# Graph layer on one core: counts packed to 106 columns a place, one add a place, 16 gathered places in place of 18

## The edit

A place's product is now 106 columns wide instead of 120. The first set's counts stay at column 0; those of the three later sets are written by ScalarE at columns loaded from a table, at the place where their first destination stands, over the end of the set before. What the last tile of a set counts for the destination that opens the next set is counted once more in that next set, by a one-column-a-block matmul with the previous set's row one-hot (`xhot`); that needs a fourth `rhot` buffer. ScalarE zeroes the last 16 columns of each count buffer (the strip) before a place. The matmul that zeroed part of a bank ahead of each of the 12 bank fills of a place is kept for the last set's three; in the others the first count matmul starts the bank, and the four banks are zeroed once before the first place. The edge sums are turned by a selection matrix which VectorE makes for each place, and added to the accumulator in one add of 2x106 elements instead of four of 2x30; their base registers are loaded at four points instead of 18. TensorE's column offsets for the next place are loaded ahead of the edge sums, not behind them. 16 places are gathered and 51 counted, where it was 18 and 49. The setup has some 17 more small VectorE operations, among them three more checks of the packing.

```diff
-    WC = QS * WS
+    WP = 106
+    CMIN, CMAX = 60, WP - WS
...
-    kinds = "CCCGCCCGCCG" * 6 + "C" + "P"
+    kinds = "CCCG" * 16 + "CCC" + "P"
...
+    RRING, SRING = HRING + 1, 4
...
-        picked = ident[:, :].rearrange("p (s w) -> p s w", w=EW)[:, :, 0:WS]
...
+        def bases_of(g):
+            return places[32 * g:32 * g + 1, PQ * QT:PQ * QT + min(PQ, NPOS - g * PQ)]
+
+        def columns_of(i):
+            g, t = i // PQ, PQ * (QT + 1) + i % PQ * (QS - 1)
+            return places[32 * g:32 * g + 1, t:t + QS - 1]
...
+                        at_col = nc.values_load_multi_w_load_instructions(columns_of(i), engines=(ACT_ENGINE,), min_val=0, max_val=CMAX)[1]
                         if n >= 2:
                             ac.wait_ge(prod_done, n - 1)
+                        nc.scalar.activation(cnt[n % 2][:, :, CMIN + WS:WP], zero_h[:, :].unsqueeze(1).to_broadcast([P, NBLK, WP - CMIN - WS]),
+                                             ACT.Copy).then_inc(strip_done, 1)
                         for s in range(QS):
                             for j in range(AB):
                                 u = (n * QS + s) * AB + j
                                 a = min(AR, NBLK - j * AR)
                                 ac.wait_ge(bank_full, u + 1)
-                                nc.scalar.activation(cnt[n % 2][:, j * AR:j * AR + a, s * WS:(s + 1) * WS],
+                                to = slice(0, WS) if s == 0 else bass.ds(at_col[s - 1], WS)
+                                if s:
+                                    ac.wait_ge(cnt_done, u - AB + 1)
+                                    ac.wait_ge(strip_done, n + 1)
+                                nc.scalar.activation(cnt[n % 2][:, j * AR:j * AR + a, to],
                                                      bank[u % NBANK][:, 0:a * WS].rearrange("p (a w) -> p a w", a=a), ACT.Copy).then_inc(cnt_done, 1)
...
+            sfv = bt[:, 0:FULL].rearrange("p (i t) -> p i t", t=ST)[:, :, 0:1].rearrange("p (i s) o -> p i (s o)", s=QS)
+            cols = chk[:, 0:NSET].rearrange("p (i s) -> p i s", s=QS)
+            nc.vector.memset(selc[:, NQUAD:NPOS], -1.0)
+            link(nc.vector.tensor_tensor(cols, sfv, sfv[:, :, 0:1].to_broadcast([P, NQUAD, QS]), ALU.subtract))
             for g in range(4):
                 mine = places[32 * g:32 * g + 1]
                 lo, hi = g * PQ * QT, min(NT, (g + 1) * PQ * QT)
-                first, end = g * PQ * QS, min(NSET + 1, (g + 1) * PQ * QS)
+                first, end = g * PQ, min(NPOS, (g + 1) * PQ)
+                last = min(end, NQUAD)
...
+                rows = slice(32 * g, 32 * g + 32)
+                nc.vector.tensor_scalar(selc[rows, 0:NQUAD].rearrange("p (i o) -> p i o", o=1), cols[rows, :, g:g + 1], pcol[rows, :], float(-32 * g), ALU.add, ALU.add)
+            link(nc.vector.tensor_copy(selc[0:32, NQUAD:NPOS], pcol[0:32, :]))
+            nc.vector.tensor_reduce(ext[:, 8:9], cols[:, :, QS - 1:QS], axis=AX.XY, op=ALU.max)
+            link(nc.vector.tensor_reduce(ext[:, 9:10], cols[:, :, QS - 1:QS], axis=AX.XY, op=ALU.min))
...
+            nc.vector.tensor_tensor(xkey[:, :], key[:, 0:FULL].rearrange("p (i t) -> p i t", t=ST)[:, :, ST - 1],
+                                    chk[:, 0:FULL].rearrange("p (i t) -> p i t", t=ST)[:, :, ST - 1], ALU.subtract)
+            nc.vector.tensor_reduce(ext[:, 6:7], chk[:, 0:FULL].rearrange("p (i t) -> p i t", t=ST)[:, :, ST - 1:ST], axis=AX.XY, op=ALU.max)
...
-                    sets = sets_of(i)
-                    if i % PQ % BQ == 0:
-                        loaded = nc.values_load_multi_w_load_instructions(bases_of(i), engines=(DVE_ENGINE,), min_val=0, max_val=N - 1)[1]
-                        bases.update((QS * i + n, v) for n, v in enumerate(loaded))
+                    if i % PQ == 0:
+                        loaded = nc.values_load_multi_w_load_instructions(bases_of(i // PQ), engines=(DVE_ENGINE,), min_val=0, max_val=N - 1)[1]
+                        bases.update((i + n, v) for n, v in enumerate(loaded))
                     ve.wait_ge(fold_done, units[unit_of[i]][-1] + 1)
                     ve.wait_ge(prod_done, unit_of[i] + 1)
-                    for s, _ in sets:
-                        a = acc[:, :, bass.ds(bases[QS * i + s], WS)]
-                        if QS * i + s:
-                            ve.wait_ge(acc_add, QS * i + s)
-                        last = nc.vector.tensor_tensor(a, a, folded[i][:, :, s * WS:(s + 1) * WS], ALU.add).then_inc(acc_add, 1)
-                    ve.wait_ge(acc_add, QS * i + len(sets))
+                    a = acc[:, :, bass.ds(bases[i], WP)]
+                    if i:
+                        ve.wait_ge(acc_add, i)
+                    nc.vector.tensor_tensor(a, a, folded[i], ALU.add).then_inc(acc_add, 1)
+                    ve.wait_ge(acc_add, i + 1)
...
+                def edge_sel(i):
+                    if i >= SRING:
+                        ve.wait_ge(fold_done, i - SRING + 1)
+                    nc.vector.tensor_scalar(sel[:, i % SRING, :], iota_b[:, 0:WP], selc[:, i:i + 1], None, ALU.is_equal).then_inc(sel_ready, 1)
+
                 def count_hots(i, s):
                     u = c_nth[i] * QS + s
                     if u >= HRING:
                         ve.wait_ge(bank_full, (u - HRING + 1) * AB)
+                    if s:
+                        nc.vector.tensor_scalar(xhot[:, u % HRING, :], xk[:, :], xkey[:, i * QS + s - 1:i * QS + s], None, ALU.is_equal)
                     for k in range(ST):
                         t = i * QT + s * ST + k
                         nc.vector.tensor_scalar(zhot[:, u % HRING, k, :], zk[:, :], key[:, t:t + 1], None, ALU.is_equal)
-                        last = nc.vector.tensor_scalar(rhot[:, u % HRING, k, :], zk[:, 0:P], row[:, t:t + 1], None, ALU.is_equal)
+                        last = nc.vector.tensor_scalar(rhot[:, u % RRING, k, :], zk[:, 0:P], row[:, t:t + 1], None, ALU.is_equal)
                     last.then_inc(hot_ready, 1)
...
+                        edge_sel(i)
...
-                        nc.tensor.matmul(o[:, :, COVER:WS], zero_b[:, :], zk[:, 0:AR * (WS - COVER)].rearrange("p (a w) -> p a w", a=AR),
-                                         start=True, stop=False, skip_group_check=True)
+                        if s == QS - 1:
+                            nc.tensor.matmul(o[:, :, COVER:WS], zero_b[:, :], zk[:, 0:AR * (WS - COVER)].rearrange("p (a w) -> p a w", a=AR),
+                                             start=True, stop=False, skip_group_check=True)
                         for k in range(ST):
-                            last = nc.tensor.matmul(o[:, :, 0:WT] if k == 0 else o[:, :, bass.ds(offs[s * ST + k], WT)], rhot[:, u % HRING, k, :],
+                            last = nc.tensor.matmul(o[:, :, 0:WT] if k == 0 else o[:, :, bass.ds(offs[s * ST + k], WT)], rhot[:, u % RRING, k, :],
                                                     zhot[:, u % HRING, k, j * AR * WT:(j + 1) * AR * WT].rearrange("p (a w) -> p a w", a=AR),
-                                                    start=False, stop=(k == ST - 1), skip_group_check=True)
+                                                    start=(k == 0 and s < QS - 1), stop=(k == ST - 1), skip_group_check=True)
+                            if k == 0 and s:
+                                nc.tensor.matmul(o[:, :, 0:1], rhot[:, (u - 1) % RRING, ST - 1, :],
+                                                 xhot[:, u % HRING, j * AR:(j + 1) * AR].rearrange("p (a w) -> p a w", w=1),
+                                                 start=False, stop=False, skip_group_check=True)
                             if k == ST - 1:
                                 last.then_inc(bank_full, 1)
...
-                    n = len(sets_of(i))
+                    te.wait_ge(sel_ready, i + 1)
                     for a, w in enumerate((rows[:, 0:D], rows[:, D:EC].to_broadcast([P, P]))):
-                        last = nc.tensor.matmul(folded[i][:, a, 0:n * WS].rearrange("p (s w) -> p s w", s=n), w, picked[:, 0:n, :],
+                        last = nc.tensor.matmul(folded[i][:, a, :], w, sel[:, i % SRING, :],
                                                 start=False, stop=True, skip_group_check=True)
                     last.then_inc(fold_done, 1)
...
+                offs = places_in(0)
+                for b in range(NBANK):
+                    for h in range(2):
+                        nc.tensor.matmul(bank[b][:, h * Q // 2:(h + 1) * Q // 2], zero_b[:, :], zk[:, 0:Q // 2], start=(h == 0), stop=True,
+                                         skip_group_check=True)
                 for u, unit in enumerate(units):
                     some = product(units[u - 1][0]) if u else lambda n: None
-                    offs = places_in(unit[0])
                     for s in range(QS):
                         count(unit[0], s, offs, some)
                         if u and s == 1:
```

(67 more changed lines are left out.)

## The program it belongs to

```python
h = jnp.maximum(_layernorm(x, axis=-1), 0.0)
m = node_feats[src] + edge_feats            # node_feats is h
summed = jax.ops.segment_sum(m, dst, num_segments=n)
deg = jax.ops.segment_sum(jnp.ones((m.shape[0],), dtype=m.dtype), dst, num_segments=n)
hv_new = summed / jnp.maximum(deg, 1.0)[:, None]
h = (1.0 + eps[0]) * node_feats + hv_new
h = h @ W1 + b1
h = jax.nn.relu(_batchnorm(h, gamma1, beta1))
h = h @ W2 + b2
h = jax.nn.relu(_batchnorm(h, gamma2, beta2))
return x + h
```

## Where the time went without the edit

| | before |
|---|---|
| median of 3 runs | 1079.6 us |
| profiled execution: time, span | 1072.31 us, 1070.4 us |
| PE busy, granted clock | 874.1 us (82%), 0.946 of full speed |
| DVE busy | 824.2 us (77%) |
| ACT busy | 443.2 us (41%) |
| POOL busy | 749.3 us (70%) |
| chain that ended last | PE 51%, DVE 24%, POOL 11%, issue 8% |
| gathers (POOL) | 432, mean 1610 ns |

### One profiled run, no edit

The page is one execution under the profiler, slowest core; times in us unless marked ns, Lnnn a source line. Parts: engine busy times, 40 slices in busy tenths (PEclk is TensorE's granted clock), DMA queues, the critical chain, the costliest instruction groups (busy, mean ns, idle before and its releaser), DMA issues.

```text
span 1070.4 us, 39435 instructions
## 1 busy us (share of the span) xinstructions
PE 874.1 (82%) x15164; PEld 820.4 (77%) x15164; DVE 824.2 (77%) x3165; ACT 443.2 (41%) x786; POOL 749.3 (70%) x471
## 2 busy tenths in 40 slices
PE   1203889978999889998989998999989898997886
PEld 0202888977999779988888988898989898987433
DVE  5898777777878586869787787788958886884666
ACT  0851334433444334444444444444434444441484
POOL 0363888888888888888888888888888888700400
PEclk9655999998999989999999999999999999999898
DMA  7053985866685767767695958777688686520403
GB/s 200 0 183 107 248 190 109 193 137 145 133 197 112 176 136 154 170 140 166 140 213 97 213 114 193 160 152 173 134 183 181 133 182 140 111 62 3 121 0 120
DMA packets 184210, 153.17 MB, mean 143 GB/s; under 512 B 10744, under 2 KB 144736, under 8 KB 183904
## 3 DMA queue, kind: packets, MB, share of 16 engines
q1 hardware_dynamic: 114932, 118.83, 39.2%
q0 software_dynamic: 62784, 28.60, 22.3%
q10 hardware_dynamic: 6316, 3.20, 1.1%
HBM read 142.49 MB, written 8.10 MB: 141 GB/s over the span
## 4 chain that ended last, share of the span: by engine, by line
PE 51%; DVE 24%; POOL 11%; issue 8%; DVEq 2%; DMA 2%; ACTq 1%; SPq 0%; ACT 0%
PE ps L775 23%; PE ps L729 13%; POOL stage L341 11%; DVE stage L582 7%; DVE rhot L583 5%; PE ps L751 4%; PE ps L726 3%; PE ps L761 2%; PE ps L823 2%; PE ps L845 2%; DVE acc L545 2%; DVE acc L563 2%; DVEq L555 2%; DVE dhot L572 1%; ACTq L378 1%
## 5 line engine op out<-in xcount | busy, mean ns | idle before, releaser
L341 POOL DMA_INDIRECT stage<-h_rows,gidx x432 | 695.4, 1610 | 140.9 <-issue 131.3
L729 PE MATMUL ps<-stage,rhot 128*128 128x119 f16 x3528 | 629.9, 229 | 1.7 <-issue 1.6
L582 DVE TENSOR_SCALAR stage<-zk,key 128x358 f16<-128x358 f16 x1176 | 415.6, 353 | 92.9 <-PE ps L729 87.6
L729 PEld LDWEIGHTS ps<-stage,rhot 128*128 128x128 f16 x3528 | 345.7, 98 | 5.6 <-issue 4.3
L775 PE MATMUL ps<-stage,hp 128*128 128x120 f16 x3675 | 328.6, 220 | 2.2 <-issue 2.2
L775 PE MATMUL ps<-cnt_b,hp 128*128 128x120 f16 x3528 | 319.4, 220 | 7.4 <-issue 7.4
L583 DVE TENSOR_SCALAR rhot<-zk,row 128x128 f16<-128x128 f16 x1176 | 297.9, 253 | 0.0
L775 PEld LDWEIGHTS ps<-stage,hp 128*128 128x128 bf16 x3675 | 290.6, 102 | 3.2 <-issue 2.8
L775 PEld LDWEIGHTS ps<-cnt_b,hp 128*128 128x128 bf16 x3528 | 281.3, 102 | 7.4 <-issue 7.0
L406 ACT ACTIVATE stage<-ps 128x510 f16<-128x510 f32 (+1 forms) x300 | 174.3, 581 | 230.3 <-PE ps L729 229.7
L406 ACT ACTIVATE cnt_b<-ps 128x510 f16<-128x510 f32 (+1 forms) x288 | 167.3, 581 | 205.0 <-PE ps L729 205.0
(11 more groups left out here) (100 smaller groups left out, 393.9 us busy)
## 6 DMA issues: line engine op xcount, KB each, us to landing
stage<-in_edge_attr SPq DMA_DIRECT2D x72, 384.0 KB, 10.4
stage<-h_rows,gidx POOLq DMA_INDIRECT x432
stage<-in_x ACTq DMA_DIRECT2D x4, 768.0 KB, 9.0
h_rows<-stage SPq DMA_DIRECT2D x1, 3072.0 KB
out_x<-acc SPq DMA_DIRECT2D x12, 256.0 KB
tables<-acc SPq DMA_DIRECT2D x1, 1664.0 KB, 8.6
stage<-in_edge_attr SPq DMA_DIRECT2D x49, 0.5 KB
acc<-in_src SPq DMA_DIRECT2D x1, 768.0 KB
```

The lines of the kernel that those rows point to most:

```text
L341: gp.indirect_dma_start(rows, None, h_rows[:, :], bass.IndirectOffsetOnAxis(ap=idx, axis=0), compute_op=op).then_inc(landed, 16)
L582: nc.vector.tensor_scalar(zhot[:, u % HRING, k, :], zk[:, :], key[:, t:t + 1], None, ALU.is_equal)
L729: last = nc.tensor.matmul(o[:, :, 0:WT] if k == 0 else o[:, :, bass.ds(offs[s * ST + k], WT)], rhot[:, u % HRING, k, :], zhot[:, u % HRING ...
```

## Forecast, written ahead of the run

TensorE was taken to bound the places: 1080 us, minus 49 us for 51 units at about 15.9 us, plus 5 us of setup, gave 1036; slower early places and shrinking gather waits made it 1033 us, range 1010 to 1062.

## Timing with the edit

Run time went down by 3.3%.

The change makes the kernel faster: 1042.7 us median of 4 runs (1038.3 to 1051.4) against 1080.3 us, a ratio of 0.967 (95% interval 0.960 to 0.974). On another chip, where the kernel before took 1073.5 us, it was 1042.9 us, 0.971 (0.966 to 0.977). So it gives 30 to 38 us. The profiled execution of the first set, 1051.4 us, happens to be its slowest; the profile of the other chip, an execution of 1042.7 us and called the second profile, is used where the two kernels are compared in microseconds.

What follows compares the result with a forecast made beforehand.

Steps and rivals of the forecast that it cites:

- short matmuls: In each unit on TensorE, nine short matmuls of 17 columns are added, estimated at 0.3 to 0.5 us.
- two more units: In the places, 51 units take 811 us where 49 took 860: 49 us less.
- 15.9 us: TensorE's time for a unit after the change, against 17.6 us read in 400 to 700 us before.
- 3 us for that: Early places run slower than the stretch read and gather waits shrink there, so 1033 us instead of the summed 1036.
- Product of 106 columns in place of 120: In each unit on TensorE, 14 of 120 columns go in 147 product matmuls, 0.86 us less.
- Zeroing matmuls: In each unit on TensorE, nine zeroing matmuls go, 0.65 us less.
- 0.6 us a unit of waits for one-hots: TensorE's waiting for VectorE's one-hots, 0.6 us a unit, should mostly go.
- the issue time of the offset loads only moves: TensorE's issue time at its offset loads moves elsewhere, with no saving counted.
- VectorE's relief: VectorE loses base loads (6.15 us every four places) and three of four adds, against two or three short operations added.
- stays ahead: GpSimd, at 1.9 us a gather with 48 fewer, takes 45 us a gathered place against 48 for its three units.
- Setup: Setup before the places grows by 3 to 6 us, with strided operations of 0.6 us.
- The rival: On TensorE, weight loading sets 55 ns a matmul; a unit takes 17.3 us, the kernel 1107 us; chance of slower 0.08.

## Afterwards

### Why the prediction was right, and where it was off

1033 us was forecast, with 1010 to 1062 as the range; 1042.7 us was measured. The direction and the main mechanism were right: TensorE's stream of matmuls bounds the places (the stretch between setup and network in which they are worked off), and the main cause of the gain is that it has less to stream. Its streaming time fell by 34.9 us, from 798.4 to 763.5 us, although two more units were counted; the forecast's terms for columns, zeroing and short matmuls, and two more units give 34 us. About 3 us of the measured fall are a clock that was at half for 17 us in place of 24.

That the number came so close is in part luck. The forecast made a unit (a counted place with what follows it) 15.9 us by a stretch in the middle of the kernel (400 to 700 us); it took 16.7 us, which is 40 us over 51 units. But the kernel before had spent 24 us more in its places than the middle's 17.6 us a unit would give: its units up to 400 us took 18.7 us, with almost all its waits for gathers and all its 24 us at half clock. The forecast gave 3 us for that; after the change hardly any of it was left (16.9 us a unit up to 400 us, 16.6 in the middle).

- Product of 106 columns in place of 120, forecast 0.86 us a unit: with the columns back alone TensorE streamed 36 us longer, and the kernel took 1059.4 us against 1042.9, +16.5 us. Zeroing matmuls, forecast 0.65 us a unit: with the nine back alone it streamed 32 us longer and the kernel took 1063.0 us, +20.1 us. Both sizes of the stream are right, but what they are worth in time is about half of it, since slower streaming had fewer holes to show.
- The step that failed is the idle time. The forecast held that 0.6 us a unit of waits for one-hots mostly go and the issue time of the offset loads only moves, so that TensorE's idle time in the places falls by about 17 us. It rose by 3 us. The drains (TensorE's idle time at the offset loads, once a unit) fell by 6 us and waits for gathers and edge loads by 11 us, but holes in mid-unit that end 2.3 to 2.8 us after a 16 KB packet of instructions began grew from 14 to 36 us. With the product at 120 columns they were 21 us; with the offsets loaded early in the kernel before they were 9 us, and with them loaded late in the changed kernel 38 us. So the faster use of instructions brings them out, not the place of the loads. That a late packet is what TensorE waits for is read from these times; no run changed the loading itself.
- The 0.6 us a unit of waits for one-hots was misread. It is 10.0 us in the 300 us of the middle, and 6.3 of these are drains for the offset loads, of 1.0 us like all others, in which the one-hots became ready. True waits for VectorE were 3.7 us there, 0.2 us a unit, and hardly changed: 9.1 us in all the places before, 8.2 us after.
- "The issue time only moves" was wrong in its own right: the early loading alone made the kernel before 17.2 us faster (1056.4 against 1073.5 us), and taking it out of the changed kernel cost 26.4 us. A drain was 1.0 us ahead of the counts and is 0.7 us ahead of the edge sums, 0.8 us in the changed kernel; that is 14 of the 17.2 us.
- VectorE's relief (one add, base registers at 4 points in place of 18) took away no wait that TensorE had; it kept the faster stream from running into VectorE. Cutting the add in four and loading 16 bases at a time again made the changed kernel 31.8 us slower (1074.7 us), with 30 us of waits for one-hots, through pauses of VectorE at the loads, 3.4 to 6.5 us long. The 6.15 us that the forecast read for a load was one of the longest: at twelve of the loads before the change VectorE stood for 3.0 to 3.6 us.
- GpSimd "stays ahead" held for 16 gathered places: waits for gathers and edge loads fell from 13 to 2 us, and GpSimd has 0% of the chain that ended last in the second profile (4% in the first). With 18 gathered and 49 counted places in the changed kernel it took 1050.8 us, 7.9 us more, and 66% of the chain are gathers; with the early loads alone in the kernel before it is 56%. So the full gain needed two gathered places fewer.
- Setup grew by 3.4 us, inside the forecast 3 to 6.

The rival, that loading 128-column weights sets the 55 ns of a matmul, so that 106 columns save nothing, fell: a fill of 18 matmuls went from 0.99 to 0.94 us, and the short 17-column matmul holds the stream for 0.03 us. The Trainium skill's page "TensorE: Matmul & The Clock Gate", section "Back-to-back issue gap", states about 81 ns a matmul at 128 columns for a stream of weight loads and matmuls. Here such a stream ran at 52 to 55 ns with 106 to 120 columns, so the measurement decides, and the page's isolated gap, N/2.4 + 2.5 ns, is the nearer of its two.

The single parts, undone one by one, cost 16.5, 20.1, 31.8, 26.4 and 7.9 us, far more than the 30 to 38 us of the whole. Three of the undone kernels (adds and base loads, late offset loads, 18 gathered places) are slower by idle time and by the half clock beside it, two (columns, zeroing) by the stream itself. The parts lean on each other, so none of these numbers is a part's share; only the early loads were measured on the kernel before. What stays open is what each other part would give there.

### What to carry to other kernels

When an engine streams small instructions back to back, count three costs apart: what it streams, the points where it drains, and its code. Making the stream faster uses code faster, and here half of what the narrower matmuls saved came back as holes behind 16 KB packets of instructions; look in the timeline for idle time on issue that no register load explains. A wait can carry another's name: before counting on a wait to go, look when the instruction that it names ended, and whether waits of the same length stand there under another name. An engine with 20% idle time can still hold another up by one long pause: compare that pause, and the work around it, with what lies ready for the other engine at that moment, not its share of busy time. And a register load that drains an engine costs by where it stands, so try it at another point, which is a one-line edit.

### What the runs showed of the hardware

- Holes by code. Of 125 instruction packets of 16 KB between 176 us and the end of the places of the changed kernel, 31 left TensorE idle in mid-unit for more than 0.3 us, 2.4 us at most, always until 2.3 to 2.8 us after the packet began. A packet itself takes 0.9 to 1.5 us.
- The clock falls beside long holes. After a hole of 1.9 us that ended at 448.12 us the granted clock fell to half (1.2 GHz) for 3.4 us; windows of the first profile after (busy times, then the clock):

```profile
440.00:448.00 8.00, 6.22 (x118) 6.11 (x115) 7.64 (x34) 4.35 (x8) 6.78 (x5) 1.00 0.96 233
448.00:452.00 4.00, 3.88 (x45) 3.88 (x45) 3.19 (x15) 1.17 (x2) 3.39 (x3) 0.57 0.36 45
452.00:460.00 8.00, 7.16 (x181) 6.84 (x178) 3.26 (x14) 2.74 (x6) 6.72 (x5) 1.00 0.47 95
```

  Each such fall in the places stood within a few microseconds of a hole, mostly one of 1.6 us or more and at times while it still lasted, and not each of these holes brought one: the 2.36 us that ended at 531.11 us did not. Time at half clock in the places was 10 us in the kernel with wide products and 44 us in that with 18 gathered places. With the offset loads late it was 17 us more than in the changed kernel, and the same matmuls streamed 9.5 us longer.
- At loads of 16 registers VectorE stood idle for 3.4 to 4.1 us twelve times and for 6.2 to 6.5 us three times (with the adds cut in four); loading 24 stopped TensorE for 1.0 us ahead of count matmuls and for 0.7 to 0.8 us ahead of edge sums.
